# Fifty maxima tiles inside stage one instead of 24, none alone ahead of the loop, and query copies and casts on ScalarE

## The chip, the cores and the metric

The kernel runs on 1 core of one Trainium2 chip. Times are device microseconds of one launch. The kernel before took 4180.21 us, the median of 3 runs (4175.88 to 4180.32).

## What is computed

Two transformer layers over x of 4 sequences of 2048 rows of 256. Layer 0 is causal linear attention (16 heads of 16, features elu + 1) and a ternary linear map; layer 1 is softmax attention without a mask (16 query heads, 4 key and value heads) and a mixture of 8 experts (64 wide, best 2). Cut to what the change touches, with `q`, `k`, `v` already per head:

```python
xn = layernorm(x)
x = x + linear_attention(xn) @ W_out + xn @ ternary(W).T + bias
xn = layernorm(x)
q, k, v = xn @ Wq + bq, xn @ Wk + bk, xn @ Wv + bv
attn = softmax(einsum("bghnd,bhsd->bghns", q, k) / 4)      # HD ** 0.5 = 4
x = x + (einsum("bghns,bhsd->bghnd", attn, v) @ Wo + bo) + experts(xn)
```

## The kernel before, in words

Engines run hand-written orders and meet at semaphores. The four sequences are done one after the other; each has two stages.

**Stage one** goes over 16 tiles of 128 rows as a software pipeline: turn i (from -2 to 17) does the front of tiles i+2 and i+1 (statistics, projections), the linear attention of tile i, and the second layer's projections and experts of tiles i-1 and i-2. TensorE's order in a turn starts at L1193, VectorE's at L876, ScalarE's at L598, GpSimd's at L461. PSUM has 8 banks, `bk_(j, 0..3)` for the tiles of parity j. On VectorE residual_0 (L767) of a turn is followed by statistics (L769, L772), GpSimd's power (L400, L402), normal_x1 (L778); on TensorE follow turn_x1 (L1100), which turns normal_x1's result, and chunk_products (L1050), whose result VectorE masks (L749).

For the softmax attention, queries and keys are kept in q1 and k12 as rows split into bf16 parts (high, middle, low), so that a bf16 product is close to float32. The parts come from VectorE: high_part (L790), rest (L797), middle_part (L805), low_part (L814). The token-major copies are qtok (high by ScalarE, L575; middle by VectorE, L815), ktok (four copies by GpSimd, L449) and qlow (ScalarE). TensorE turns them (query_rows and key_rows, both through L1130) and VectorE (query rows, L857) and ScalarE (key rows, L589) take them out of PSUM.

**Maxima.** The softmax needs a shift per query: the largest score. The scores are computed twice. A maxima tile is (pu, r, c): 128 queries of head pair and query block `pu`, row block r, against 512 keys of block c; its two matmuls (one per side, L1173) fill two banks, and VectorE reduces each to one column of mx (L874 in stage one, L924 in stage two). There are 512 such tiles for a sequence. When all columns of a pu are there, VectorE takes the row maxima (L928), GpSimd splits them into the bf16 parts of qlow (L487 to L491), and shift_rows (L1273, L627) makes them the second operand of the scores.

24 tiles, two each in turns 5 to 16 (`early`), lie inside stage one: slot 0 ahead of chunk_output, slot 1 behind it. After turn 17, 14 tiles (LEAD) run by themselves ahead of the loop, with shift_rows(0) after the ninth and shift_rows(1) after the last. The other 474 go in the loop.

**Stage two** is a loop of 256 steps: 16 groups (query block and key head) of 16 key tiles. A step has two maxima tiles as long as there are any (steps 0 to 236), four pairs of score matmuls (L1248, L1251), two exponentials on ScalarE (L648), and the weighted values of the step before (L1261). shift_rows for the next group's two pairs stand at key tiles 6 and 14. SP issues the loads of x, the store of the stage-one residual and the loads and stores of y.

## Time and profile before

| | |
|---|---|
| median of 3 runs | 4180.21 us (4175.88 to 4180.32) |
| profiled execution, its own time | 4171.41 us |
| its span | 4169.7 us |
| mean granted clock of TensorE | 0.98 |
| busy: TensorE, VectorE, ScalarE, GpSimd | 95%, 85%, 62%, 17% |
| turn of stage one (without, with two maxima tiles) | 18.03 us, 19.39 us |
| a sequence | about 1037 us |

A row of a timeline gives the start from the beginning of the span, the duration, the engine, the line of the kernel, what it writes and reads, the number of instructions merged and, in brackets, the idle time before it with what ended it. PE is TensorE, DVE VectorE, ACT ScalarE, POOL GpSimd. Durations overlap at the ends, as instructions are pipelined; the distance between starts says what one costs in a row of them. TensorE has two levels of granted clock, 1.2 and 2.4 GHz (0.50 and 1.00 in the views).

### The profile page before, as it was taken

How to read it: one execution, taken by the hardware profiler on the slowest of the kernel's cores; microseconds unless marked ns; L12 is line 12 of the kernel's file. 1: busy time of each engine (PE TensorE's matmuls, PEld its weight loads, DVE VectorE, ACT ScalarE, POOL GpSimd, SP SyncE). 2: the span in 40 equal slices, each digit the busy share in tenths (PEclk: the TensorE clock that was granted, in tenths of full speed). 3: DMA queues.
4: the chain of work that ended last, by engine and by line, in shares of the span. 5: the costliest groups of instructions: out<-in, count | busy, mean ns of one | idle time of the engine just before them, and what ended most of it. 6: DMA issues, size and time to landing. Idle time of an engine off the chain costs nothing.

```text
span 4169.7 us, 76467 instructions
## 1 busy us (share of the span) xinstructions
PE 3959.6 (95%) x30854; PEld 1587.1 (38%) x30854; DVE 3537.5 (85%) x6998; ACT 2565.1 (62%) x3330; POOL 720.8 (17%) x1373
## 2 busy tenths in 40 slices
PE   6998999999899899999989989999998998999999
PEld 4663222222566222222256622222226662222222
DVE  5887999996588899999568889999956888999995
ACT  2334777778333477777833347777773335777777
POOL 5451000000354100000045400000004540000000
PEclk9998999999999899999999989999999998999999
DMA  1000000000000000000000000000000000000000
GB/s 49 16 14 16 1 11 1 11 6 1 16 14 14 16 1 11 1 11 6 1 16 15 15 14 1 11 11 1 6 1 16 16 11 13 1 11 11 1 6 6
DMA packets 43408, 42.45 MB, mean 10 GB/s; under 512 B 8112, under 2 KB 42800, under 8 KB 43056
## 3 DMA queue, kind: packets, MB, share of 16 engines
q1 hardware_dynamic: 43056, 37.57, 2.9%
q8 instruction: 244, 4.00, 0.4%
q14 instruction: 108, 0.88, 0.1%
HBM read 20.78 MB, written 16.78 MB: 9 GB/s over the span
## 4 chain that ended last, share of the span: by engine, by line
PE 80%; DVE 15%; ACT 2%; POOL 2%; issue 1%; POOLq 0%; DVEq 0%; ACTq 0%
PE bank L1261 24%; PE bank L1173 15%; PE bank L1248 10%; PE bank L1251 10%; PE bank L1115 3%; DVE am L749 3%; PE bank L1124 3%; DVE mx L924 2%; PE bank L1050 2%; DVE osb L778 2%; ACT am L648 2%; PE bank L1092 1%; PE bank L1306 1%; PE bank L1077 1%; PE bank L1130 1%
## 5 line engine op out<-in xcount | busy, mean ns | idle before, releaser
L924 DVE TENSOR_REDUCE mx<-bank 128x1 f32<-128x512 f32 x3904 | 2424.0, 682 | 59.0 <-PE bank L1173 48.2
L648 ACT ACTIVATE am<-bank 128x1024 f32<-128x1024 f32 x2048 | 1984.7, 1021 | 617.8 <-PE bank L1251 613.0
L1261 PE MATMUL bank<-am,v 128*32 128x512 f32 x8192 | 1094.5, 606 | 2.6 <-ACT am L648 2.6
L1173 PE MATMUL bank<-k,q 64*128 64x512 bf16 x4096 | 811.0, 393 | 106.1 <-DVE mx L924 61.1
L1248 PE MATMUL bank<-q,k 64*128 64x512 bf16 x4096 | 784.4, 380 | 4.7 <-ACT am L648 0.3
L1251 PE MATMUL bank<-q,k 34*128 34x512 bf16 x4096 | 782.9, 379 | 0.0
L1173 PEld LDWEIGHTS bank<-k,q 64*128 64x128 bf16 x4096 | 197.2, 93 | 1234.9 <-DVE mx L924 1123.7
L487 POOL TENSOR_TENSOR qlow<-mmax,minus_one 128x8 bf16<-128x8 f32 x128 | 29.4, 229 | 2541.1 <-DVE mmax L928 2541.1
L1248 PEld LDWEIGHTS bank<-q,k 64*128 64x128 bf16 x4096 | 202.4, 95 | 241.6 <-ACT am L648 93.5
L1251 PEld LDWEIGHTS bank<-q,k 34*128 34x128 bf16 x4096 | 201.2, 95 | 208.2 <-issue 5.3
L1261 PEld LDWEIGHTS bank<-am,v 128*32 128x32 f32 x8192 | 161.4, 108 | 257.2 <-issue 247.6
L749 DVE TENSOR_TENSOR am<-bank,causal 128x512 f32<-128x512 f32 x256 | 158.9, 683 | 89.1 <-PE bank L1050 89.1
L936 DVE RECIPROCAL rden<-bank 128x16 f32<-128x16 f32 x64 | 16.4, 257 | 192.8 <-PE bank L1283 192.8
L449 POOL TENSOR_SCALAR ktok<-am 128x256 bf16<-128x256 bf16 (+1 forms) x256 | 170.2, 692 | 0.0
L1165 PE MATMUL bank<-woe,am 128*128 128x256 f32 x512 | 127.6, 392 | 11.3 <-ACT am L596 5.5
L627 ACT ACTIVATE q<-bank 128x512 bf16<-128x512 bf16 x128 | 76.4, 597 | 89.6 <-PE bank L1273 82.3
L1115 PE MATMUL bank<-wu,xn2T 128*128 128x512 f32 x256 | 130.9, 635 | 0.0
L548 ACT ACTIVATE osb<-bank 128x256 f32<-128x256 f32 x64 | 24.6, 384 | 166.4 <-PE bank L1084 166.4
L1014 PE MATMUL bank<-wqkv,xnT 128*128 128x512 f32 x256 | 126.2, 617 | 0.0
L1124 PE MATMUL bank<-wve,xn2T 128*128 128x512 f32 x256 | 123.3, 605 | 0.0
L874 DVE TENSOR_REDUCE mx<-bank 128x1 f32<-128x512 f32 x192 | 122.3, 675 | 0.0
L508 ACT ACTIVATE xnT<-bank 128x256 f32<-128x256 f32 x64 | 24.6, 384 | 145.4 <-PE bank L997 145.4
(163 smaller groups left out, 3905.3 us busy)
## 6 DMA issues: line engine op xcount, KB each, us to landing
xin<-in_L_attn_x_dram SPq DMA_DIRECT2D x64, 128.0 KB, 2.0
xres_dram<-xn2T SPq DMA_DIRECT2D x64, 128.0 KB, 1.7
yt<-xres_dram SPq DMA_DIRECT2D x16, 512.0 KB, 3.8
out_dram<-yt SPq DMA_DIRECT2D x16, 512.0 KB, 2.9
wqkv<-in_L_attn_W_qkv_dram SPq DMA_DIRECT2D x1, 768.0 KB, 5.1
wu<-in_L_ffn_Wu_dram SPq DMA_DIRECT2D x2, 256.0 KB, 5.0
wve<-in_L_ffn_Wv_dram SPq DMA_DIRECT2D x2, 256.0 KB, 5.5
woe<-in_L_ffn_Wo_dram SPq DMA_DIRECT2D x1, 512.0 KB, 6.0
```

Of the source, the lines that this page charges most:

```text
L449: last = g.tensor_scalar(ktok[j][:, side, :, first:first + (times - 1) * every + 1:every, :], k[i].unsqueeze(2).broadcast_to([P, KV, times ...
L648: a.activation(probs[step % PROBS_RING][:, 2 * pair:2 * pair + 2, :], score_banks(entry), ACT.Exp, scale=HD ** -0.5).then_inc(s["s_read"], 1)
L749: v.tensor_tensor(am_rows[j][:, r, :, :, :], bk_(j, r).rearrange("p (c i q) -> p c i q", c=C, i=2), causal[:].unsqueeze(1).unsqueeze(1).br ...
L924: v.reduce_max(mx[i][:, side, r, c:c + 1], m_bank(entry), AX_X).then_inc(s["m_read"], 1)
L1014: last = mm(bk_(j, 2), xnT[j][:, c, :], wqkv[:, c, D:3 * D], start=c == 0, stop=c == C - 1)
L1115: last = mm(bk_(j, 1), xn2T[j][:, c, :], wu[:, c, :], start=c == 0, stop=c == C - 1)
L1124: last = mm(bk_(j, 2), xn2T[j][:, c, :], wve[:, c, :], start=c == 0, stop=c == C - 1)
L1165: last = mm(bk_(j, 2)[:, 0:D], sT[j][:, c, :], woe[:, c, :], start=c == 0, stop=c == ER // P - 1)
L1173: yield mm(banks_of_sides[side], q1[half, jj, at:at + P], k1[half, jj // 2, c * 512:(c + 1) * 512], start=True, stop=True)
L1248: mm(score_banks(entry)[:, side, :], k1[half, g, key], q1[half, jj, at], start=True, stop=False)
L1251: last = mm(score_banks(entry)[:, side, :], k2[some, g, key], low[some, :], start=False, stop=True)
L1261: last = mm(banks[HB * h:HB * (h + 1), O_BANK, :], v1[:, kc, grp % KV, :], probs[step % PROBS_RING][:, h, :], start=kc == 0, stop=kc == KC ...
```

## The change

- Maxima tiles inside stage one: 4 slots in each of turns 5 to 16 (turn 15's four and turn 16's first two are of the last 512 keys, in strips of 256 and 128 keys over two or four row blocks), and 2 in turn 17: 50. Slots 0 and 1 are ahead of chunk_output, slot 2 between experts_u and to_tokens, slot 3 between project_output and turn_hidden; on VectorE slots 0 and 1 are ahead of gates, slot 2 behind silu, slot 3 at the turn's end, ahead of the next residual_0. Turn 17's two stand first in the turn, each with its row maxima. New waits on `early_read` guard the banks.
- No tiles alone ahead of the loop; both shift_rows stay there. The remaining 462 are spread evenly over steps 0 to 236.
- ScalarE takes over high_part, the middle copy of the queries, the taking of query rows out of PSUM (behind turn_hidden), and the two high copies of the keys; GpSimd keeps two of its four key copies, the first released by part1.
- Key rows use another bank, and in turn 16 stand ahead of experts_v (ScalarE: ahead of tanh_u). Query rows use a bank of the other parity. turn_hidden on ScalarE moves from the next turn's start to the end of its own.
- mx gets two more columns and four buffers.

The diff, cut to its core:

```diff
-LEAD = 14
-SHIFT_LEAD = (8, LEAD - 1)
-EARLY_FROM = 5
-SLOTS = 2
-S_RING, M_RING, PROBS_RING, MAX_RING, Q2_RING = 2, 3, 2, 2, 4
+S_RING, M_RING, PROBS_RING, MAX_RING, Q2_RING = 2, 3, 2, 4, 4
...
+def max_block(pu, r, c):
+    return pu, r, 1, c * 512, 512, c
+LAST_KEYS = {13: [(pu, r, 2, S - 512, 256, 3) for pu in range(2) for r in (0, 2)],
+             14: [(pu, 0, 4, S - 256, 128, 4) for pu in range(2)],
+             15: [(pu, 0, 4, S - 128, 128, 5) for pu in range(2)]}
+EARLY_BY_TURN = {5 + 4 * c + pu: [max_block(pu, r, c) for r in range(RB)] for c in range(2) for pu in range(4)}
+EARLY_BY_TURN.update({13 + pu: [max_block(pu, r, 2) for r in range(RB)] for pu in range(2)})
+EARLY_BY_TURN.update({15: LAST_KEYS[13], 16: LAST_KEYS[14] + [max_block(2, r, 2) for r in range(2)], 17: LAST_KEYS[15]})
+EARLY = [(i, slot) for i in sorted(EARLY_BY_TURN) for slot in range(len(EARLY_BY_TURN[i]))]
+EARLY_TILES = [EARLY_BY_TURN[i][slot] for i, slot in EARLY]
+MAXIMA = [max_block(pu, r, c) for pu in range(2, PUS) for r in range(RB) for c in range(KBLOCKS)
+          if max_block(pu, r, c) not in EARLY_TILES]
 MTILES = len(MAXIMA)
+LAST_OF = {one[0]: m for m, one in enumerate(MAXIMA)}
+FILLED = GROUPS * KC - KC - 3
...
+    def upto_step(n):
+        return min(MTILES, -(-MTILES * n // FILLED))
+    return range(upto_step(step), upto_step(step + 1))
...
+def early_banks(i, slot):
+    a, f = i % 2, (i - 1) % 2
+    if i == TILES + 1:
+        return (((0, 3), (0, 1)), ((0, 0), (1, 3)))[slot]
+    return (((f, 3), (f, 0)), ((a, 3), (a, 0)), ((f, 3), (f, 0)), ((a, 3), (a, 0 if i == TILES else 1)))[slot]
+def early_after(e):
+    mine = early_banks(*EARLY[e])
+    return max([2 * x + 2 for x in range(e) for bank in early_banks(*EARLY[x]) if bank in mine], default=0)
...
+        def key_rows_bank(t):
+            return bk_(t % W, 1) if t < TILES - 1 else bk_((t + 1) % W, 1)
+        def query_rows_bank(t):
+            return bk_((t + 1) % W, 2)
...
+                    k = [part[j][i][:, D:NQK].rearrange("p (h d) -> p h d", d=HD) for i in range(3)]
+                    pool.wait_ge(s["part1"], n)
+                    g.tensor_tensor(carry[:, j:j + 1], minus_half[:], minus_half[:], ALU.mult)
+                    g.tensor_scalar(ktok[j][:, 0, :, 1:8:2, :], k[1].unsqueeze(2).broadcast_to([P, KV, 4, HD]), 1.0, None, ALU.mult)
                     pool.wait_ge(s["part2"], n)
-                    last.then_inc(s["ktok"], 1)
+                    g.tensor_tensor(carry[:, W + j:W + j + 1], minus_half[:], minus_half[:], ALU.mult)
+                    g.tensor_scalar(ktok[j][:, 1, :, 1:6:4, :], k[2].unsqueeze(2).broadcast_to([P, KV, 2, HD]), 1.0, None, ALU.mult
+                                    ).then_inc(s["ktok"], 1)
 
...
-                def query_heads(t):
+                def high_part(t):
+
+                    j, n = t % W, upto(b, t)
+                    act.wait_ge(s["qkv"], n)
+                    a.activation(part[j][0], qkv[j][:, 0:NQK], ACT.Copy).then_inc(s["part0"], 1)
+
...
+                    head = part[j][0][:, D:NQK].rearrange("p (h d) -> p h d", d=HD)
+                    a.activation(ktok[j][:, 0, :, 0:8:2, :], head.unsqueeze(2).broadcast_to([P, KV, 4, HD]), ACT.Copy)
+                    a.activation(ktok[j][:, 1, :, 0:8:4, :], head.unsqueeze(2).broadcast_to([P, KV, 2, HD]), ACT.Copy)
+                def middle_copies(t):
+                    j, n = t % W, upto(b, t)
+                    act.wait_ge(s["part1"], n)
+                    a.activation(qtok[j][:, :, 2:4, :], part[j][1][:, 0:D].rearrange("p (h d) -> p h d", d=HD).unsqueeze(2)
+                                 .broadcast_to([P, H, 2, HD]), ACT.Copy)
...
-                for i in range(-2, TILES + W):
-                    if is_tile(i - 2):
-                        turn_hidden(i - 2)
+                for i in range(-2, TILES + 1):
                     if is_tile(i):
                         turn_keys(i)
                     if is_tile(i + 1):
...
                         copy_x1(i - 1)
                     if is_tile(i + 1):
                         exp_queries(i + 1)
+                    if is_tile(i - 1):
+                        high_part(i - 1)
+                    if is_tile(i + 1):
                         exp_keys(i + 1)
                     if is_tile(i - 1):
-                        query_heads(i - 1)
+                        high_copies(i - 1)
                     if is_tile(i):
                         take_output(i)
                     if is_tile(i - 1):
+                        middle_copies(i - 1)
                         exp_gate(i - 1)
                         query_lows(i - 1)
+                    if i == TILES:
+                        key_rows(i - 1)
+                    if is_tile(i - 1):
                         tanh_u(i - 1)
                     if is_tile(i):
                         turn_output(i)
-                    if is_tile(i - 1):
+                    if is_tile(i - 1) and i < TILES:
                         key_rows(i - 1)
+                    if is_tile(i - 1):
+                        turn_hidden(i - 1)
+                        query_rows(i - 1)
                 def shift_rows(pu):
...
                     dve.wait_ge(s["prj_ps"], n)
                     v.tensor_tensor(qkv[j][:], bk_(j, 0)[:, 0:QKV1 + E], bias1_row[:], ALU.add).then_inc(s["qkv"], 1)
-                def high_part(t):
+                def best_two(t):
                     j, n = t % W, upto(b, t)
                     dve.wait_ge(s["qkv"], n)
-                    v.tensor_copy(part[j][0], qkv[j][:, 0:NQK]).then_inc(s["part0"], 1)
-
-                def best_two(t):
...
+                def row_maxima(pu, done, count):
+                    i = pu % MAX_RING
+                    dve.wait_ge(s[done], count)
+                    dve.wait_ge(s["m2"], b * PUS + pu + 1)
+                    v.reduce_max(mmax[i][:], mx[i][:, :, :, 0:max_columns(pu)], AX_X).then_inc(s["mmax"], 1)
...
-                        high_part(i - 1)
                     if is_tile(i + 1):
                         phi_queries(i + 1)
                     if is_tile(i - 1):
...
                         low_part(i - 1)
                     if is_tile(i + 1):
                         phi_keys(i + 1)
-                    early(i, 0)
+                    if i <= TILES:
+                        early(i, 0)
+                        early(i, 1)
                     if is_tile(i - 1):
                         gates(i - 1)
-                    early(i, 1)
-                    if is_tile(i - 1):
-                        gate_sum(i - 1)
                     if is_tile(i):
                         divide(i)
                     if is_tile(i - 1):
+                        gate_sum(i - 1)
                         silu(i - 1)
+                    early(i, 2)
                     if is_tile(i + 2):
                         statistics_x(i + 2)
                     if is_tile(i - 1):
                         times_v(i - 1)
                     if is_tile(i + 2):
                         normal_x(i + 2)
-                    if is_tile(i - 1):
-                        query_rows(i - 1)
+                    early(i, 3)
...
+                    if has_early(t_ - 2, 3):
+                        pe.wait_ge(s["early_read"], early_entry(b, t_ - 2, 3) + 1)
...
+                    if is_tile(t_ - 3):
+                        pe.wait_ge(s["qa"], n - 3)
...
+                    if slot == 1 and is_tile(i):
+                        pe.wait_ge(s["am"], upto(b, i) * 4)
+                    if early_after(e):
+                        pe.wait_ge(s["early_read"], b * 2 * len(EARLY) + early_after(e))
+                    max_tile(EARLY_BY_TURN[i][slot], [bk_(*one) for one in early_banks(i, slot)], "early_ps")
 
                 for i in range(-2, TILES + W):
+                    if i == TILES + 1:
+                        early(i, 0)
+                        early(i, 1)
...
-                    early(i, 0)
+                    if i <= TILES:
+                        early(i, 0)
+                        early(i, 1)
                     if is_tile(i):
                         chunk_output(i)
-                    early(i, 1)
                     if is_tile(i - 1):
                         experts_u(i - 1)
+                    if i == TILES:
+                        key_rows(i - 1)
+                    early(i, 2)
                     if is_tile(i):
                         to_tokens(i)
                     if is_tile(i - 1):
...
                     if is_tile(i):
                         turn_output(i)
                     if is_tile(i - 1):
+                        if i < TILES:
+                            key_rows(i - 1)
                         query_rows(i - 1)
-                        key_rows(i - 1)
                     if is_tile(i):
                         project_output(i)
+                    early(i, 3)
...
-                pe.wait_ge(s["xres"], (b + 1) * TILES + W)
                 pe.wait_ge(s["v1"], (b + 1) * TILES)
                 pe.wait_ge(s["kt"], (b + 1) * TILES + W)
-                pe.wait_ge(s["early_read"], early_entry(b + 1, 0))
-                for m in range(LEAD):
-                    maxima(m)
-                    if m in SHIFT_LEAD:
-                        shift_rows(SHIFT_LEAD.index(m))
+                pe.wait_ge(s["qa"], (b + 1) * TILES)
+                pe.wait_ge(s["early_read"], early_entry(b + 1, *EARLY[0]))
+                shift_rows(0)
+                shift_rows(1)
+                pe.wait_ge(s["xres"], (b + 1) * TILES + W)
                 for step in range(STEPS):
                     grp, kc = divmod(step, KC)
```

Lines of the diff that carry no sign stand before and after alike.

## Rows read from the trace of the kernel before

**Rows 1.** The page, busy time of each engine, share of the span, instructions
```profile
PE 3959.6 (95%) x30854; PEld 1587.1 (38%) x30854; DVE 3537.5 (85%) x6998; ACT 2565.1 (62%) x3330; POOL 720.8 (17%) x1373
```
**Rows 2.** Timeline of TensorE, a turn without maxima tiles (turns 4 and 5)
```profile
108.60 1.15 PE L1050 MATMUL bank<-phiqx,xn 32*128 32x256 f32 x16
...
126.63 0.71 PE L1050 MATMUL bank<-phiqx,xn 32*128 32x256 f32 x8
```
**Rows 3.** Chain that ended last, turn 13 to turn 14 (start, us, what)
```profile
281.71 1.14 PE bank L1050 x16
...
296.26 0.93 PE bank L1092 x4
297.22 0.43 DVE x L767
...
299.25 1.36 DVE osb L778
...
301.10 1.13 PE bank L1050 x16
```
**Rows 4.** Timeline of TensorE, turn 13, its two maxima tiles
```profile
286.90 0.39 PE L1173 MATMUL bank<-k,q 64*128 64x512 bf16 x2
287.22 1.16 PE L1061 MATMUL bank<-phiqT,state 128*128 128x128 f32 x8
...
289.83 0.39 PE L1173 MATMUL bank<-k,q 64*128 64x512 bf16 x2 [0.44 <-DVE mx L874]
```
**Rows 5.** Timeline of TensorE: last turn_x1, first tile of steps 0 and 3
```profile
337.34 0.38 PE L1100 MATMUL bank<-ident,osb 128*128 128x128 f32 x2
...
372.79 0.61 PE L1173 MATMUL bank<-k,q 64*128 64x512 bf16 x2 [0.24 <-DVE mx L924]
...
383.74 0.39 PE L1173 MATMUL bank<-k,q 64*128 64x512 bf16 x2
```
**Rows 6.** Windows: busy PE, PEld, DVE, ACT, POOL; granted clock; DMA share, GB/s
```profile
351.00:358.00 7.00, 3.52 (x16) 1.82 (x16) 3.92 (x7) 0.52 (x1) 0.00 (x0) 1.00 0.15 51
358.00:382.00 24.00, 15.62 (x70) 3.93 (x69) 20.09 (x34) 5.07 (x6) 1.33 (x6) 0.50 0.10 35
```
**Rows 7.** Timeline of TensorE: two filled steps, two steps without tiles
```profile
1001.26 0.39 PE L1173 MATMUL bank<-k,q 64*128 64x512 bf16 x2
...
1003.75 0.39 PE L1173 MATMUL bank<-k,q 64*128 64x512 bf16 x2
...
1007.73 1.06 PE L1261 MATMUL bank<-am,v 128*32 128x512 f32 x8
1009.71 1.07 PE L1261 MATMUL bank<-am,v 128*32 128x512 f32 x8
```
**Rows 8.** Groups of VectorE from 165 to 300 us (busy, mean ns, idle before)
```profile
L790 DVE CAST am<-qkv 128x320 bf16<-128x320 f32 x7 | 2.3, 326 | 0.2
L815 DVE COPY phiqx<-am 128x512 bf16<-128x512 bf16 x7 | 2.0, 280 | 0.0
```
**Rows 9.** Groups of ScalarE from 165 to 300 us
```profile
L589 ACT ACTIVATE k<-bank 128x1024 bf16<-128x1024 bf16 x7 | 7.2, 1024 | 3.6 <-PE bank L1130 3.6
```
**Rows 10.** Timeline of VectorE, turn 13
```profile
289.10 1.27 DVE L874 TENSOR_REDUCE mx<-bank 128x1 f32<-128x512 f32 x2
290.29 0.14 DVE L822 TENSOR_SCALAR gt<-gt 128x1 f32<-128x1 f32 x1
...
296.20 0.68 DVE L857 COPY q<-bank 128x1024 bf16<-128x1024 bf16 x1
```
**Rows 11.** Timeline of VectorE, turn 16, its low part
```profile
341.71 0.48 DVE L814 TENSOR_TENSOR am<-qkv,am 128x320 bf16<-128x320 f32 x1
```
**Rows 12.** Timeline of all engines: a row maximum and GpSimd's last part of it
```profile
359.41 0.19 DVE L928 TENSOR_REDUCE mmax<-mx 128x8 f32<-128x32 f32 x1
...
360.27 0.23 POOL L491 TENSOR_TENSOR qlow<-mrest,minus_one 128x8 bf16<-128x8 f32 x1
```
**Rows 13.** Two lines of VectorE over the run: duration min/median/max, first and last start
```profile
L797 DVE TENSOR_TENSOR qkv<-qkv,am x64: 470/472/493, 59.3 to 3447.0; 128x320 f32<-128x320 f32 x64
...
L778 DVE TENSOR_SCALAR osb<-x,mv,rstd x64: 411/1350/1354, 51.1 to 3442.7; 128x256 f32<-128x256 f32 x64
```

More of the change, by code:

```diff
@@ L1166, in project_hidden, with max_tile @@
                     last.then_inc(s["y1_ps"], 1)
-                def max_tile(pu, r, c, banks_of_sides):
-                    (qt, jj), at = divmod(pu, HPAIRS), pu // HPAIRS * QB + r * P
-                    for side in range(2):
-                        half = slice(side * HALF, (side + 1) * HALF)
-                        yield mm(banks_of_sides[side], q1[half, jj, at:at + P], k1[half, jj // 2, c * 512:(c + 1) * 512],
-                                 start=True, stop=True)
+                def max_tile(tile, banks_of_sides, done):
+                    pu, r, rows, key, wide, column = tile
+                    qt, jj = divmod(pu, HPAIRS)
+                    for i in range(rows):
+                        at = qt * QB + (r + i) * P
+                        for side in range(2):
+                            half = slice(side * HALF, (side + 1) * HALF)
+                            last = mm(banks_of_sides[side][:, i * wide:(i + 1) * wide], q1[half, jj, at:at + P],
+                                      k1[half, jj // 2, key:key + wide], start=True, stop=True)
+                            if i == rows - 1:
+                                last.then_inc(s[done], 1)
@@ L1233, in maxima @@
                     pe.wait_ge(s["m_read"], m_entry(b, "max", m, 1) + 1)
[L1234 to L1235 removed]
+                    max_tile(MAXIMA[m], [m_bank(m_entry(b, "max", m, side)) for side in range(2)], "m_ps")
                 def scores(step, pair):
```

128 lines of the change are left out of this document (60 added, 68 removed).

## The prediction

> **What bounds the kernel now.** I read the page first: TensorE is busy nearly throughout, VectorE not far behind [rows 1]. Such shares average over two stages, so I then read the chain of waits over one full turn of stage one, the timelines of the engines there, the same for the passage into stage two, and the loop.
>
> A turn of stage one without maxima takes 18.03 us (126.63 − 108.60) [rows 2]; one with two maxima tiles takes 19.39 us (301.10 − 281.71) [rows 3]. In the latter the chain runs through TensorE from chunk_products (L1050) to project_output (L1092), then into VectorE's residual_0 (L767), and 3.88 us later (301.10 − 297.22), through the statistics, GpSimd's power and normal_x1, to the next chunk_products. So residual_0 is on the path: whatever makes it start late lengthens the turn. TensorE also stands 0.44 us before its second tile, waiting for VectorE's reduction of the first [rows 4].
>
> Between the stages there is a hole. From turn_x1 of the last tile (337.34) to the first tile of the loop (372.79) it is 35.45 us [rows 5], and in the greater part of it TensorE waits for VectorE's reductions of the 14 tiles alone ahead of the loop; the granted clock is half (1.2 GHz) from 358 to 382 [rows 6]. In the loop a step with two tiles takes 2.49 us (1003.75 − 1001.26), an empty one 1.98 us (1009.71 − 1007.73) at its quickest [rows 7]; TensorE is the bound there.
>
> **The change, part by part**, for one sequence of four. Tiles: 24 + 14 + 474 before, 50 + 0 + 462 after.
>
> *Copies off VectorE.* L790 (0.33 us), L815 (0.28) and the query rows L857 (0.68) leave it [rows 8, 10]. ScalarE gets them, with two key copies of its own; its query-row copy is priced by the key rows of equal shape, 1.02 us [rows 9]. GpSimd keeps two of its four key copies, the first of them released earlier. ScalarE is the least used of the three and most of its copies come while it would wait. Cover: the new cast (high_part) sits where VectorE needs it next, so the 0.33 us isn't all won; query_rows stands ahead of the next turn's turn_keys copy, which TensorE needs only some 3.9 us after residual_0. If that cover went, each tenth would be a tenth of a turn. I take zero for ScalarE, bounded by −0.3 (a copy gone from the path) and +0.5 us a turn (one such copy in it).
>
> *Turns 5 to 14: two more tiles each.* I follow the chain. TensorE from L1050 to L1092 took 14.40 us (the chain shows 14.55, since it starts a line where the one before ends). The second tile no longer waits for the first's reduction, as it has banks of its own: −0.44, and about 0.07 of hand-over. Slot 2 adds 0.32 us, the start-to-start of a tile (287.22 − 286.90) [rows 4], and I estimate 0.1 for the change of operand kind. So L1092 starts after 14.31. Slot 3 comes 0.95 after it (L1092 to L767 is 0.96 in the chain). Now the new wait: in VectorE's order slot 3's two reductions stand ahead of residual_0. They start when the tile is there, 0.39 + 0.05 later, and take 1.19 us (290.29 − 289.10) [rows 10]. Residual_0 starts 16.9 us after L1050, where it was 15.51 (297.22 − 281.71). Then the 3.88 us as before: **20.8 us a turn, +1.4**. This cost doesn't hang on how full VectorE is; it is the order. It comes nine times (the intervals from turn 5 to 14): +12.6. Bounds: +0.5 (TensorE alone, below) and +2.8 (VectorE late, below). The other new waits of TensorE on a reduction (before turn_x, turn_x1, the ternary product, turn_hidden) find it done by this schedule: zero, and were one of them late, it would be behind slot 3 and so in the same 1.4.
>
> Is VectorE late beyond that? It reached its query-row copy at 296.20, 14.5 after L1050 [rows 10]. Ahead of that point it gains one pair (slot 2, +1.19; slots 0 and 1 were there as its two), loses about 0.3 of copies, and 0.3 of its waits close up: about 15.1, against 15.7 when slot 3 arrives. Some half a microsecond of slack.
>
> *Turns 15 and 16's start.* Turn 15's four tiles are narrow ones of several matmuls, 512 columns to a bank as before, so their reductions are priced alike. Here no state addition follows, residual_0's chain is shorter, and part of the delay is covered: +2.1 in all for both intervals.
>
> *The passage.* Now counted from 337.34. The low part ended at 342.19 [rows 11]. VectorE then has six slots of 1.19 (7.1), the gates and gate_sum (about 1.2), silu and the product with their short waits (1.6), two row maxima (0.4), and about 0.6 where slot 0 of turn 17 waits for the bank that turn 16's slot 3 has just been read from. Then the second pair's way through GpSimd and back: 1.1 us from a row maximum to the last of three operations (360.27 + 0.23 − 359.41) [rows 12], of which 0.2 is counted, and 0.4 for the transposes. Sum 12.2 us from 342.2, so about 354.4; at half clock some of TensorE's parts, and tanh behind the key rows on ScalarE, cost 0 to 2 us more. I take 355.3, 18.0 us after turn_x1 in place of 35.45: **−17.4**. Queued behind the new waits on TensorE are shift_rows and the loop alone; the last residual and its DMA come after the row maxima but hold only the loop's start, and are done by then. SP's queue is not passed by anything.
>
> *The loop.* 12 tiles fewer. The two tiles of a step cost 2.49 − 1.98 = 0.51 [rows 7], so 0.255 each: −3.1. Bounds: nothing (ScalarE's two exponentials catch up) and −12 × 0.32 = −3.8. The deadlines hold: pair 2 is complete by step 3, pair 31 by step 236, used at step 238, as before.
>
> *The clock.* Steps 0 to 2 took 10.95 us (383.74 − 372.79) [rows 5] against 7.5 at full clock. I don't know whether the loop starts slow again, as turns 16 and 17 stay thin: I keep the 3.4 us in (no gain); the other end is −3.4.
>
> **Sum** a sequence: +12.6 + 2.1 − 17.4 − 3.1 = −5.8; four: **−23 us**. The profiled execution took 4171.4 us, so it would take 4148; the median shown is 8.8 us above it, at 4180.2, and the forecast goes by the median: **4157 us**.
>
> **A rule against the change.** Two-input work of VectorE beside GpSimd's appears unslowed: L797, with both inputs in SBUF, has 470 to 493 ns over all 64, though GpSimd's two_heads often starts beside it; L778, with one tensor, goes from 411 to 1350 ns beside GpSimd's state addition [rows 13]. The change starts a GpSimd key copy at part1, beside low_part (L814), which has two SBUF inputs. The Trainium skill, GPSIMD Engine Reference, Key points, has both kinds contending, since the two engines share their way into SBUF. By that rule low_part would wait for the copy's end, about half a microsecond; by row L797 it doesn't. Either fits the slack; it counts in the rival below.
>
> **Rivals.**
> *TensorE alone bounds the turn* (0.12): if residual_0's wait is covered, a turn is 18.03 + 4 × 0.32 + about 0.6 for three changes of kind and hand-over, 19.9, +0.5 and not +1.4: nine turns, four sequences, −32 more: 4125. Against it stands the order itself.
> *The loop starts at full clock* (0.12): −3.4 × 4 more, 4143. For it: full clock held until 358, past the new start [rows 6]; against it: the thin turns ahead.
> *The passage saves little* (0.15): the key rows, tanh and the last slots wait on one another at half clock, and 12 us are saved, not 17.4: +21, 4178, no measurable change.
> *Slower: VectorE's queue is the bound* (0.11). It is late at slot 3 in every turn. Price: low_part and normal_x each slowed as L778 is, by 0.94 us; less 0.5 of slack, +1.4 a turn, +50 in all, 4207. It decides from +0.65 a turn beyond my forecast (5.8 / 9), so from VectorE 1.15 us later than I have it.
> *The change not doing what it says* I don't count: the tiles are in the code and their number adds up.
>
> **How the numbers follow.** 0.50 for the forecast. Its own range is 4138 to 4175 (ScalarE's and the passage's bounds). The range takes in the clock, most of TensorE alone, and the slower case to about half its price: 4118 to 4192. About 0.2% (8 us) is what a measurement of this kernel can tell from no change. Faster: nearly all of the forecast, TensorE alone and the clock, a little of the third case: 0.72. Same 0.17, slower 0.11.
>
> **What would show it.** Right: turns 6 to 13 near 20.8 us, VectorE in slot 3's reductions as the last releaser ahead of residual_0, an idle of TensorE of about a microsecond before turn_x1, no run of lone maxima tiles, the loop begun some 18 us after the last turn_x1. Wrong: turns under 20.2 or over 21.4, VectorE waiting for ScalarE's part0, GpSimd's copies stretching L814's successor, or the loop's start still more than 23 us behind.

## The result and the profile after

The kernel after takes 4125.22 us (median of 4 runs, 4118.19 to 4131.21) against 4178.05 us (4172.28 to 4180.32) of the kernel before in the same session: ratio 0.9875, interval 0.9851 to 0.9899. It is faster by 53 us. The forecast was 23 us faster, with a range of 4118 to 4192.

The profiled execution is one of the slower ones of after, 4131.19 us. Its page, busy time of each engine, answers to [rows 1]:

```profile
PE 3939.3 (95%) x30982; PEld 1580.9 (38%) x30982; DVE 3458.9 (84%) x6806; ACT 2714.4 (66%) x3650; POOL 645.1 (16%) x1309
```

VectorE lost 79 us of busy time and ScalarE gained 149; the shares of TensorE and VectorE are as before. They say nothing of where the time went, so the chain that ended last is read next, over one full turn of after (turn 13's end to the next one's; start, us, what). It answers to [rows 3]:

```profile
270.48 1.35 DVE osb L838
271.83 0.04 issue
271.88 0.44 PE bank L1166 x2
272.32 1.13 PE bank L1112 x16
...
286.72 0.92 PE bank L1156 x4
287.64 0.37 PE bank L1246 x2
288.01 0.06 DVE mx L917
288.07 0.54 issue
288.61 0.68 DVE mx L917
289.29 0.34 DVE x L827
...
290.65 0.55 POOL rstd L431
291.20 0.03 issue
291.23 1.35 DVE osb L838
292.59 0.04 issue
292.63 0.44 PE bank L1166 x2
```

The turn is 20.75 us (292.63 − 271.88), where it was 19.39. From project_output (L1156) the chain goes through slot 3's tile (L1246), through its two reductions on VectorE (L917), and only then to residual_0 (L827). VectorE was waiting for the tile, as its timeline says (start, us, idle before in brackets):

```profile
288.00 1.29 DVE L917 TENSOR_REDUCE mx<-bank 128x1 f32<-128x512 f32 x2 [0.43 <-PE bank L1246]
289.21 0.41 DVE L827 TENSOR_TENSOR x<-x,bank 128x256 f32<-128x256 f32 x1
```

So it was not late, and what it adds is the order alone. The wait that this puts on TensorE shows ahead of turn_x1. TensorE's timeline of after: that wait, then the last turn_x1 of the stage, the loop's first tile, and the first tile of step 3. The last three answer to [rows 5]:

```profile
292.63 0.44 PE L1166 MATMUL bank<-ident,osb 128*128 128x128 f32 x2 [1.18 <-DVE osb L838]
...
352.21 0.44 PE L1166 MATMUL bank<-ident,osb 128*128 128x128 f32 x2 [0.48 <-DVE osb L838]
...
369.72 0.39 PE L1246 MATMUL bank<-k,q 64*128 64x512 bf16 x2
...
377.24 0.39 PE L1246 MATMUL bank<-k,q 64*128 64x512 bf16 x2
```

The passage is 17.51 us (was 35.45), and steps 0 to 2 take 7.52 us (were 10.95). The windows of after (length, busy PE, PEld, DVE, ACT, POOL, granted clock, DMA share, GB/s) answer to [rows 6]:

```profile
358.00:365.00 7.00, 4.41 (x31) 2.32 (x32) 6.37 (x15) 2.34 (x5) 1.81 (x4) 1.00 0.00 0
365.00:369.50 4.50, 4.49 (x30) 3.44 (x31) 3.20 (x7) 0.97 (x2) 1.33 (x6) 0.62 0.00 0
369.50:377.50 8.00, 7.19 (x60) 2.00 (x61) 7.41 (x13) 6.70 (x8) 0.00 (x0) 1.00 0.45 150
```

Half clock (1.2 GHz) shows for only a few microseconds ahead of the loop, and the loop begins at 2.4 GHz. Before, it stood at 1.2 GHz from 358 to 382. At the end of the passage two paths tie. TensorE's last projection of stage one (L1235, at the low clock) ends where its shift_rows (L1357) begin, and the last of GpSimd's three operations on the second pair's row maxima lands at 369.34 (369.11 + 0.23). TensorE's timeline of after, then GpSimd's:

```profile
365.83 3.33 PE L1235 MATMUL bank<-woe,am 128*128 128x256 f32 x8
368.99 0.80 PE L1357 MATMUL bank<-ident_b,qlow 128*128 128x128 bf16 x8
...
369.11 0.23 POOL L520 TENSOR_TENSOR qlow<-mrest,minus_one 128x8 bf16<-128x8 f32 x1
```

The account of one sequence, from starts in the two traces (us, before → after; the first sequence's, but for steps 3 to 236, which are the mean of the four). The second row is the two intervals from turn_x1 of turn 14 to that of turn 16:

| stretch | before | after | difference | forecast |
|---|---|---|---|---|
| turns 5 to 14, nine intervals | 174.45 | 186.76 | +12.3 | +12.6 |
| turns 15 and 16 | 36.68 | 38.83 | +2.15 | +2.1 |
| last turn_x1 to the loop's first tile | 35.45 | 17.51 | −17.9 | −17.4 |
| steps 0 to 2 | 10.95 | 7.52 | −3.4 | 0 |
| steps 3 to 236 | 624.8 | 621.2 | −3.6 | −3.1 |
| sum | | | −10.5 | −5.8 |

Four sequences give −42; the stretches between sequences add 1.1 (82.07 → 83.16 over the three of them), and a few tenths each come at the start and the end of a sequence; the two spans differ by 40.2 (4169.7 → 4129.5). The other 12.6 of the 53 are in which execution was profiled: before's was 6.6 us under its median (4171.41 against 4178.05), after's 6.0 over (4131.19 against 4125.22). Two runs of after took 4118.19 and 4119.24 us at a mean granted clock of 0.996, the two others 4131.19 and 4131.21 at 0.992. The faster runs of after are those with the higher clock, and the traces of the experiments show where the clock differs.

### The profile page after: what moved, and what is told of

Read it like the earlier page. It is cut to its first block, busy times and chain, and to the rows that moved or that the text cites. A ratio compares the mean times of both kernels' runs of the same rounds, so it can differ in the third digit from the quotient of the medians.

```text
span 4129.5 us, 76887 instructions
## 1 busy us (share of the span) xinstructions
PE 3939.3 (95%) x30982; PEld 1580.9 (38%) x30982; DVE 3458.9 (84%) x6806; ACT 2714.4 (66%) x3650; POOL 645.1 (16%) x1309
## 4 chain that ended last, share of the span: by engine, by line
PE 85%; DVE 8%; ACT 3%; POOL 2%; issue 2%; POOLq 0%; DVEq 0%; ACTq 0%
PE bank L1345 24%; PE bank L1246 15%; PE bank L1332 10%; PE bank L1335 10%; PE bank L1076 3%; PE bank L1181 3%; PE bank L1190 2%; ACT am L708 2%; DVE mx L917 2%; PE bank L1174 2%; DVE osb L838 2%; PE bank L1066 2%; PE bank L1112 2%; PE bank L1123 2%; PE bank L1127 2%
## 5 line engine op out<-in xcount | busy, mean ns | idle before, releaser
L917 DVE TENSOR_REDUCE mx<-bank 128x1 f32<-128x512 f32 (+2 forms) x4096 | 2550.0, 683 | 106.1 <-PE bank L1246 99.5
L1246 PE MATMUL bank<-k,q 64*128 64x512 bf16 (+2 forms) x4224 | 789.6, 380 | 40.0 <-DVE mx L917 22.8
L1246 PEld LDWEIGHTS bank<-k,q 64*128 64x128 bf16 x4224 | 197.0, 93 | 1153.0 <-DVE mx L917 1065.4
L1235 PE MATMUL bank<-woe,am 128*128 128x256 f32 x512 | 132.8, 404 | 8.8 <-ACT am L648 2.7
L543 ACT ACTIVATE phiqT<-bank 128x256 f32<-128x256 f32 x64 | 24.6, 384 | 129.5 <-PE bank L1066 129.5
L1235 PEld LDWEIGHTS bank<-woe,am 128*128 128x128 f32 x512 | 95.7, 197 | 31.0 <-ACT am L648 18.8
L488 POOL TENSOR_TENSOR am<-am,g 128x512 f32<-128x512 f32 x64 | 66.7, 1042 | 225.6 <-DVE am L896 225.6
L1174 PE MATMUL bank<-w,xn2T 128*128 128x392 f32 x256 | 99.6, 513 | 1.9 <-ACT xn2T L585 1.9
```

Of the source, the lines that this page charges most:

```text
L917: v.reduce_max(mx[pu % MAX_RING][:, side, r:r + rows, column:column + 1] if rows == 1 else mx[pu % MAX_RING][:, side, r:r + rows, column], ...
L1174: last = mm(bk_(j, 0)[:, 0:QKV1 + E], xn2T[j][:, c, :], w1[:, c, :], start=c == 0, stop=c == C - 1)
L1235: last = mm(bk_(j, 2)[:, 0:D], sT[j][:, c, :], woe[:, c, :], start=c == 0, stop=c == ER // P - 1)
L1246: last = mm(banks_of_sides[side][:, i * wide:(i + 1) * wide], q1[half, jj, at:at + P], k1[half, jj // 2, key:key + wide], start=True, stop ...
```

## The experiments

The lines of code are those of after, unless the kernel before is named. They ran in three sessions, in which the kernel before took 4176.55 (a_again, a_defer, a_lead14, b_fill), 4178.18 (a_bfill, a_defer_bfill, a_two_slots, a_query_rows_back) and 4172.26 us (the other four); a difference in us between two sessions is good to a few us, and the ratios are to the kernel before of the same session.

### After once more

The kernel after, unchanged.

> The changed kernel as it is, timed on this chip to have its spread. Both theories: -1.0 to -1.4% against the kernel before. The clock theory: the times lie in groups some 4 us apart, and a run's time falls as its mean granted clock rises, since stretches at 1.2 GHz at the three boundaries between sequences (end of loop to the first turns) come longer or shorter; profile: turns 5 to 14 at 20.75 us, steps 0 to 3 in 7.3 us. The rival (only work counts): times within 3 us of each other, whatever the clock.

4128.84 us (4127.44 to 4132.84), ratio 0.9887 (0.9872 to 0.9902); before took 4176.55 in that session. Runs at clock 0.994, 0.993, 0.993 and 0.992, the slowest at the lowest. The turn is 20.75, steps 0 to 2 take 7.4. In its trace the three stretches between sequences (last projection of one to first turn_x1 of the next) take 29.01, 24.80 and 26.41 us, where the profile of after had 30.25, 26.45 and 26.46.

### Slot 3's reductions behind residual_0

```diff
@@ VectorE's order, at the head of a turn
                     if is_tile(i - 1):
+                        early(i - 1, 3)
                         normal_x1(i - 1)
@@ at its end
-                    early(i, 3)
+                    if i == TILES:
+                        early(i, 3)
```

> Changed kernel, on VectorE alone slot 3's two reductions stand behind the next turn's residual_0, statistics and chunk_state, ahead of normal_x1. The order theory (residual_0 waits for these reductions): residual_0 starts 1.6 us earlier, and the reductions fall where VectorE would wait for GpSimd's power and its state addition; turn 19.6 to 19.9 us in place of 20.75, idle of TensorE ahead of turn_x1 gone or under 0.3 us; 10 turns, four sequences: -35 to -46 us against the changed kernel. The rival (VectorE is full, whatever the order): turn 20.6 to 20.9, within 6 us.

4096.79 us (4096.00 to 4098.37), ratio 0.9807 (0.9794 to 0.9821), 32 us under a_again, where I expected 35 to 46. The turn is 19.65 us, −1.10. The turns are worth 10.7 us a sequence, 43 in all; 11 of it are lost between the sequences, whose three stretches take 91.5 us together and 80.2 in a_again. VectorE's timeline of this kernel, the same place in a turn:

```profile
281.95 0.42 DVE L827 TENSOR_TENSOR x<-x,bank 128x256 f32<-128x256 f32 x1
...
283.47 0.76 DVE L799 TENSOR_TENSOR osb<-bank,head_rows 128x256 f32<-128x256 f32 x2 [0.41 <-PE bank L1099]
284.14 1.28 DVE L917 TENSOR_REDUCE mx<-bank 128x1 f32<-128x512 f32 x2
285.34 0.41 DVE L838 TENSOR_SCALAR osb<-x,mv,rstd 128x256 f32<-128x256 f32 x1
```

and TensorE's, where turn_x1 has no idle ahead of it any more:

```profile
285.34 0.38 PE L1059 MATMUL bank<-ident,xn 128*128 128x128 f32 x2
285.80 0.44 PE L1168 MATMUL bank<-ident,osb 128*128 128x128 f32 x2
```

The reductions now fill the time in which residual_0's statistics are with GpSimd. A second thing comes with it: normal_x1 (L838) takes 0.41 us and not 1.34. It starts at 285.34, 1.03 us behind the start of GpSimd's state addition (284.31, 1.27 us long), where in after it started 0.07 behind it (291.23 and 291.16). The gain doesn't hang on this, as a_three_slots below loses the idle too with normal_x1 still at 1.35 us. That the place of slot 3's reductions sets the turn of after is shown. The price of the order is 1.10 us a turn, since behind it TensorE's own work is the bound, at 19.65: it is busy for 20.04 of the 20.30 us from 265.50 to 285.80.

### Three slots in four of the turns

```diff
+for i in (7, 8, 11, 12):
+    EARLY_BY_TURN[i] = EARLY_BY_TURN[i][:3]
```

> Changed kernel, slot 3 left out in four turns (7, 8, 11, 12; the four tiles go into the loop, 466 there). The order theory: only those four turns get shorter, by slot 3's 1.4 us each, to 19.3 us, and the loop gains 4 x 0.26: -4.6 us a sequence, -18 us. The fullness theory (two tiles of the four cost 2.0 us together, as the run with two slots shows, so each half): -1.0 a turn, -3 a sequence, -12 us.

4113.65 us (4111.80 to 4114.47), ratio 0.9859 (0.9844 to 0.9874), 12 us under a_again by the ratios. That is the rival's number, but the trace parts the two: the four turns lose 1.5 us each, and the five with slot 3 in this stretch nothing. Turns and loop give −18 us, as the order theory has it, and the stretches between sequences 3.4 more than in a_again. Starts of turn_x1 on TensorE in this kernel:

```profile
169.00 0.44 PE L1168 MATMUL bank<-ident,osb 128*128 128x128 f32 x2 [1.18 <-DVE osb L840]
...
188.24 0.44 PE L1168 MATMUL bank<-ident,osb 128*128 128x128 f32 x2
...
207.49 0.44 PE L1168 MATMUL bank<-ident,osb 128*128 128x128 f32 x2
```

A turn without slot 3 is 19.25 us and its idle of 1.18 is gone; the others stay at 20.75. Slot 3 costs 1.5 us in after's order, of which its TensorE time is 0.3 to 0.4. The four tiles cost about 0.35 us each in the loop (steps 3 to 236 +1.4 in a sequence, the mean of four).

### The ScalarE part alone

The copies, casts and banks as in after, the maxima as in before: two slots a turn, 14 tiles alone, two tiles a step. The two slots of a turn lie side by side, as in after, and not around chunk_output, so this is the copies and the new banks together.

```diff
-EARLY_BY_TURN = {5 + 4 * c + pu: [max_block(pu, r, c) for r in range(RB)] for c in range(2) for pu in range(4)}
...
+EARLY_BY_TURN = {5 + n: FIRST[2 * n:2 * n + 2] for n in range(len(FIRST) // 2)}
+LEAD = 14
```

> The ScalarE part alone: copies and cast on ScalarE as in the change, but the maxima as before (24 tiles, two in each of turns 5 to 16, in slots 0 and 1 side by side, 14 alone ahead of the loop, two a step). My chain: TensorE from chunk_products to project_output 13.9 us, residual_0 at 15.0, turn 18.9 us against 19.39, so -0.5 x 9 a sequence, about -18 us; passage and loop as before, clock low there as before. Rival (ScalarE's copies put a wait of 0.3 us or more into the turn): turn 19.2 us or more, at most -7 us, and turns without maxima over 18.03 us.

4152.53 us (4149.24 to 4154.99), ratio 0.9941 (0.9926 to 0.9956). The turn is 18.77 us, 0.61 under before's 19.38, and turns 15 and 16 take 35.99 (36.68). About half of the whole gain is this part; I had it inside the turn as −0.51 (the wait of 0.44 and 0.07) and zero for ScalarE; the 0.61 is not parted between copies and banks. The passage (34.4 to 36.0 us) and steps 0 to 2 (10.4) are as slow as before. From 18.77 to 20.75 the two further slots cost 1.98 us a turn; the forecast had 1.9.

### Query rows back on VectorE

```diff
@@ ScalarE
-                        query_rows(i - 1)
@@ VectorE, ahead of early(i, 3)
+                    if is_tile(i - 1):
+                        query_rows(i - 1)
```

> Changed kernel with one copy undone: VectorE takes the query rows out of PSUM again (0.68 us), ahead of slot 3's reductions. The order theory: VectorE waits 0.43 us for slot 3's tile anyway, so residual_0 comes 0.1 to 0.3 us later, turn 20.85 to 21.05, +4 to +11 us. The fullness theory (each microsecond of VectorE is a microsecond of the turn): +0.6 us a turn, +22 to +25 us.

4138.33 us (4129.38 to 4143.40), ratio 0.9911 (0.9896 to 0.9926). The turn is 20.83 us, only 0.08 longer: VectorE had 0.43 us of wait ahead of slot 3 for a copy of 0.69. The nine turns of four sequences account for 3 us of the 9.5 by which it is over a_again, and the passage, 0.5 us longer, for 2. In its trace steps 0 to 2 take 10.1 us in two of the four sequences (granted clock 0.66 in the first, against 1.00 where they take 7.4); this run can't part the rest of the total further.

### The cast back on VectorE

```diff
@@ ScalarE
-                    if is_tile(i - 1):
-                        high_part(i - 1)
@@ VectorE, behind with_biases(i - 1)
+                        high_part(i - 1)
```

> Changed kernel with the high cast back on VectorE. The order theory: VectorE has waits of 0.43 us ahead of slot 3's tile and 0.33 us ahead of L817 to lose, the turn stays within 0.1 us of 20.75 and the total within 5 us. The contention row: GpSimd's two_heads then meets the middle cast again (1.0 us) and not rest (1.26 us now), so VectorE's sum hardly moves. The fullness theory: +0.25 us a turn, +9 to +12 us.

4139.26 us (4137.81 to 4139.47), ratio 0.9919 (0.9904 to 0.9935). The turn stays at 20.75. Inside it, `rest` is again 0.47 us and the middle cast 1.01, in place of 1.26 and 0.30 (see the last section). The total is 10 us over a_again nevertheless, and all of that is outside the turns: each stretch between sequences takes 30.4 us, 11 more over the three, and the clock is 0.989. With a_query_rows_back this speaks against the fullness theory: VectorE gets a copy more, and the turn hardly moves.

### Fourteen tiles alone ahead of the loop again

```diff
+LEAD = 14
...
+                for m in range(LEAD):
+                    maxima(m)
                 for step in range(STEPS):
```

The same two lines stand in the orders of TensorE and of VectorE; the 448 others are spread evenly.

> Changed kernel with the loop's first 14 tiles put alone ahead of the loop again (448 in the loop). Work alone: passage +14 x 1.19 = +16.7 us, loop -14 x 0.26 = -3.6 us, +13 a sequence, +52 us. The clock theory adds: the granted clock falls to 1.2 GHz in this stretch, tiles at 1.39 us apart for most of it (+2) and steps 0 to 3 take 10.6 us and not 7.3 (+3.3): +18 a sequence, +73 us.

4198.01 us (4192.92 to 4201.40), ratio 1.0049 (1.0033 to 1.0064), 69 us over a_again. Work alone was to cost 52, with the clock 73. In a sequence the passage, here counted to the loop's first scores, takes 36.5 us (17.9), steps 0 to 2 10.1 (7.4), steps 3 to 236 616.8 (621.2): +18.6, +2.7, −4.3, together +17.0, four times 68. Windows of this kernel, the tiles alone and the first steps:

```profile
374.00:390.00 16.00, 6.49 (x26) 1.24 (x26) 15.14 (x26) 0.00 (x0) 0.66 (x3) 0.59 0.20 66
390.00:401.00 11.00, 10.21 (x60) 2.67 (x60) 8.56 (x15) 5.81 (x6) 0.66 (x3) 0.67 0.00 0
```

TensorE is busy for 6.49 of 16 us while VectorE reduces, and the clock goes to 1.2 GHz for most of that stretch and into the loop. Alone, this shows that the 14 tiles carry the slow start, and not yet that the clock does.

### Before with TensorE kept busy in its lead

The kernel before, with a matmul of 256 columns behind 12 of the 14 tiles. Its result is overwritten.

```diff
+                pe.wait_ge(s["osb1"], b * GROUPS + 1)
                 for m in range(LEAD):
                     maxima(m)
+                    if m not in SHIFT_LEAD:
+                        mm(banks[:, O_BANK, 0:D], ones[:], wqkv[:, 0, 0:D], start=True, stop=True)
```

> Kernel before, with one float32 matmul of 256 columns (its result is overwritten) behind 12 of the 14 tiles ahead of the loop, where TensorE waits. The clock theory: the granted clock stays at 2.4 GHz, the lead falls from 19.6 to 17 us, steps 0 to 3 from 10.6 to 7.3 us: -5 to -6 us a sequence, -20 to -25 us in all. The rival (the clock costs nothing that lies on the path): within 4 us of the kernel before.

4156.45 us (4149.92 to 4157.89), ratio 0.9947 (0.9932 to 0.9962): work was added, and the kernel is 20 us faster. Windows of this kernel over the lead and the first steps:

```profile
358.00:372.00 14.00, 11.15 (x48) 4.25 (x46) 13.93 (x26) 0.60 (x1) 1.33 (x6) 1.00 0.23 75
372.00:380.00 8.00, 6.70 (x54) 2.23 (x58) 8.00 (x14) 5.43 (x7) 0.00 (x0) 1.00 0.01 2
```

With TensorE busy for 11.15 of 14 us the clock stays at 2.4 GHz where before had 1.2 [rows 6]. Counted from score to score, steps 0 to 2 take 7.39 us in every sequence (10.6 to 10.8), the passage is 1.6 shorter, the turns are the same: 4 × 4.9 is just under 20. With that the price of the clock in the lead is shown, apart from the tiles.

### After with TensorE kept busy at a sequence's start

Sixteen such matmuls in a sequence, in turns −1 to 1, where TensorE waits for the first tiles.

```diff
+                pe.wait_ge(s["osb1"], b * GROUPS + 1)
...
+                    if i == 0:
+                        fill(3, banks[:, O_BANK, :])
...
+                    if i in (-1, 0):
+                        fill((5, 2)[i + 1], banks[:, O_BANK, :])
...
+                    if i == 1:
+                        fill(5, bk_(1, 2))
...
+                    if i == -1:
+                        fill(1, banks[:, O_BANK, :])
```

> Changed kernel with 16 float32 matmuls of 256 columns a sequence, their result overwritten, where TensorE waits in turns -1 to 1 of each sequence. The clock theory: the stretches at 1.2 GHz between the end of the loop and the first turns vanish or shrink, from the loop's last projection to the first turn_x1 24 to 25 us in each sequence (25 to 30 before), the runs lie closer together and the median falls by 5 to 15 us. The rival (the scatter between runs has another cause, such as the DMAs): the same median within 4 us and the same scatter.

4109.27 us (4108.33 to 4111.98), ratio 0.9838 (0.9825 to 0.9852), some 20 us under a_again, more than I expected. All three stretches between sequences take 24.8 us. First two windows of the kernel after, from the end of its first sequence:

```profile
1048.00:1058.00 10.00, 6.82 (x20) 3.78 (x18) 2.20 (x7) 1.18 (x3) 1.79 (x3) 0.66 0.17 55
1058.00:1068.00 10.00, 7.22 (x47) 4.61 (x47) 4.91 (x12) 2.53 (x7) 2.68 (x4) 0.67 0.04 13
```

and two of this kernel there:

```profile
1044.00:1052.00 8.00, 7.42 (x34) 5.27 (x34) 2.04 (x6) 1.80 (x6) 1.72 (x3) 1.00 0.20 67
1052.00:1060.00 8.00, 7.32 (x61) 4.62 (x61) 4.83 (x12) 2.30 (x8) 3.11 (x6) 1.00 0.06 16
```

The stretches are 24.8 us at 2.4 GHz throughout and up to 30.5 with falls to 1.2 GHz; three of them make up to 17 us. This is where a_cast_back got its 10 us, and where the traces of after and a_again, one and the same kernel, differ. Kernels without the fillers whose stretches all took 30 us (a_defer, a_cast_back) have clock 0.989 to 0.990.

The stretches between sequences aren't the whole of it. From the first to the second turn_x1 of a sequence it is 17.98 us here in all four, and 19.5 to 20.9 in a_again; the granted clock of after is 0.71 from 1079 to 1090, though TensorE is busy for all of these 11 us. Of the 18.7 us between the spans of a_again and this kernel, 9.0 lie in that first interval, 5.9 between sequences and 3.6 ahead of the very first turn_x1. That is why the gain is more than I expected: I had looked only as far as the first turn_x1.

### Both: the order mended and the start filled

> The same matmuls in the kernel with slot 3's reductions behind residual_0. By the clock theory 4080 to 4090 us, as its three boundaries show 30.5 us each and 5 of them are to be had back; by the rival 4097 us, as without.

4068.79 us (4064.81 to 4070.69), ratio 0.9739 (0.9725 to 0.9752). The edits of a_defer and a_bfill together bring 60 us over a_again, where apart they brought 32 and 20. I had expected 4080 to 4090. The excess fits the start: a_defer alone had all its stretches between sequences at 30.5 us, and here they are 24.8, which is 17; the intervals from first to second turn_x1 give 12 more, which I had left out again. Steps 0 to 2 take 10.1 us in the first and last sequence and 7.4 in the two others.

### And the passage filled as well

Six more such matmuls a sequence, in the last two turns.

```diff
                     if i == TILES:
+                        fill(1, bk_(0, 1))
                         key_rows(i - 1)
...
+                        pe.wait_ge(s["kt"], upto(b, TILES - 1) + W)
+                        fill(2, bk_(0, 1))
```

> The kernel with slot 3's reductions behind residual_0 and matmuls at the sequences' starts, with six more of them where TensorE waits in turns 16 and 17. The clock theory: the passage's stretch at 1.2 GHz goes too, steps 0 to 3 in 7.4 us in all four sequences (7.4 and 10.1 without), mean clock 1.00, 4060 to 4067 us. The rival (whether steps 0 to 3 are slow isn't set by TensorE's work in turns 16 and 17): some sequence at 10 us still, 4068 us as without.

4065.34 us (4064.56 to 4067.70), ratio 0.9744 (0.9731 to 0.9757). I expected 7.4 us for steps 0 to 2 in all four sequences; it came in three, and the first had 10.12. By the ratios the two versions can't be told apart. Both beat before by 2.6% and after by about 1.4%.

### Two tiles a step in place of an even spread

```diff
-    return range(upto_step(step), upto_step(step + 1))
+    return range(min(2 * step, MTILES), min(2 * step + 2, MTILES))
```

> Changed kernel, the 462 tiles two a step in steps 0 to 230, none after (not spread over 237). If the loop's time follows the number of tiles alone, as I had it: steps 3 to 237 within 1 us a sequence and the same total within 4 us. The rival (the spreading gives room for VectorE, which is full in steps of two tiles): steps 3 to 237 longer by 2 us or more, +8 us or more in all.

4126.74 us (4122.69 to 4128.28), ratio 0.9892 (0.9877 to 0.9907), against 0.9887 for a_again. Steps 3 to 236 take 619.6 us, 1.5 less than spread, in each of the four sequences; I had said within 1. The totals are the same by the ratios, as the stretches between sequences take 84.0 us here and 80.2 in a_again. So the even spread gives no room: it costs 1.5 us a sequence in the loop. The trace says more on the loop. Steps 3 to 230 have two tiles each, as in before, and yet take 3.1 us less than before's (606.9 against 610.0); steps 231 to 236, empty here, take 2.0 us less for their 12 tiles.

## Why the prediction was right or wrong

**The order on VectorE: right.** "Residual_0 starts 16.9 us after L1050", a turn of 20.8: it is 20.75, through the chain as written, with VectorE waiting 0.43 us for slot 3, where I had "some half a microsecond of slack". The mark of an idle of about a microsecond ahead of turn_x1 came out at 1.18. a_defer and a_three_slots show that this order is the cause.

**The copies off VectorE: right.** ScalarE's query rows take 1.02 us, as priced, and moving them back changes the turn by 0.08. With its banks the part is worth 0.61 us a turn where I had 0.51. The tenth is not parted between the two.

**The passage: right, a little short.** 17.5 us for 18.0. From the end of VectorE's low part to the loop it is 12.5 us, where I had 12.2. No tile runs alone any more, and VectorE is busy for 6.37 of the 7 us from 358.

**The loop: near in its sum, wrong in its make-up.** Steps 3 to 236 gained 3.6 us where I had 3.1, inside the bounds. But I had them as 12 tiles at 0.255, and a_two_a_step takes them apart. The 12 tiles taken out of full steps give 2.0 (0.17 each), and steps with the same two tiles as before give 3.1, which no term of my sum had and whose cause no run shows; the even spread, which I priced at nothing, takes 1.5 back. That these add up to nearly my number is luck. The four tiles that a_three_slots puts back cost 0.35 each, above my upper bound of 0.32.

**The clock: here the prediction failed.** The step is "I don't know whether the loop starts slow again, as turns 16 and 17 stay thin: I keep the 3.4 us in (no gain)". The 3.4 us went, in every sequence of the profile (3.3 to 3.4 in each): 13.4 of the 17 us by which the span gained more than forecast (40.2 against 23). The rest is small terms, as means of the four sequences 0.7 in the passage, 0.5 in the loop and 0.2 in the turns, 5.6 in all, with 1.1 between the sequences and some 0.9 elsewhere against them. So the rival "the loop starts at full clock", at 0.12, is what happened. What I weighed against it, "the thin turns ahead", was not compared with a number: before's tiles alone had TensorE busy for 15.62 of 24 us at 1.2 GHz [rows 6] and waiting for reductions between one tile and the next; after has no such stretch, and its window of 4.50 us ahead of the loop has TensorE busy for 4.49. That no tiles run alone was to be seen in the diff and the rows together. b_fill prices the clock in the lead by itself: a gain of 20 us for extra work.

Over all the traces, steps 0 to 2 are slow (10.0 to 10.95 us) in all 12 sequences with unfilled tiles alone ahead of the loop (before, a_lead14, a_two_slots), and in 5 of the 40 without such tiles. So full clock was the better forecast, though not a sure one. That after came out with all four at full clock has some luck in it: its clock falls too, ahead of the loop (0.62 from 365.00 to 369.50), and is back at 2.4 GHz when the loop starts. In a_query_rows_back a fall lies in steps 0 to 2 themselves, in two sequences of four.

**The median: a second miss, not priced at all.** I added 8.8 us for the gap between the profiled execution and the median of before, and took it as constant. It is not: before's median now lies 6.6 us over its profiled execution and after's 6.0 under its own. That made the other 12.6 us of the 53. The two quicker runs of after have the higher mean clock, and a_bfill shows what the clock at a sequence's start can do (24.8 against up to 30.5 us, three times, and 17.98 against up to 21.1 in the interval behind). That this is what parts the four runs of after is likely but not shown, as only one of them has a trace.

**The contention: the rule holds, my row was misread.** I took L797's 470 to 493 ns [rows 13] as "unslowed". In the kernel before that addition starts just ahead of GpSimd's two_heads; in after it starts behind it. VectorE's timeline of after, turn 13 first and turn 16 last, where GpSimd has no two_heads:

```profile
276.99 1.26 DVE L852 TENSOR_TENSOR qkv<-qkv,am 128x320 f32<-128x320 f32 x1
...
278.32 0.30 DVE L860 CAST am<-qkv 128x320 bf16<-128x320 f32 x1
...
355.85 0.49 DVE L852 TENSOR_TENSOR qkv<-qkv,am 128x320 f32<-128x320 f32 x1 [0.33 <-ACT am L603]
```

and GpSimd's timeline beside it:

```profile
276.87 1.04 POOL L466 TENSOR_TENSOR phiqx<-phiqT,odd_even 128x512 f32<-128x512 f32 x1
...
278.70 0.52 POOL L475 TENSOR_TENSOR carry<-minus_half 128x1 f32<-128x1 f32 x1 [0.80 <-DVE am L860]
```

In the kernel before `rest` started at 286.54 and two_heads at 286.63. In after two_heads starts 0.12 us ahead, `rest` takes 1.26 us in place of 0.49 and ends 0.34 after it; the cast behind it is back from 1.01 to 0.30. This is what the Trainium skill says (GPSIMD Engine Reference, Key points): instructions of VectorE with two SBUF inputs contend with GpSimd's. The trace agrees, with 1.26 against 0.49. The place where I looked for it, low_part, is unslowed at 0.48, and it is GpSimd's L475 beside it that stretches, 0.52 us for a column. VectorE's sum hardly moved (1.26 + 0.30 against 0.47 + 1.01), so nothing in the time rests on it; the other rivals (TensorE alone, VectorE's queue, a passage that saves little) did not come.

**Open.** What makes steps 0 to 2 slow in some sequences of a_defer_bfill, a_query_rows_back and a_defer_all_fill (10.1 us, beside 7.4 in others of the same run) is settled in part: the clock is low in these very steps. Windows of a_defer_all_fill over steps 0 to 2 of its first and its second sequence:

```profile
354.30:364.40 10.10, 9.33 (x53) 2.14 (x52) 7.20 (x12) 6.09 (x7) 0.00 (x0) 0.66 0.35 114
1364.80:1372.20 7.40, 6.61 (x53) 1.73 (x53) 7.01 (x12) 6.04 (x7) 0.00 (x0) 1.00 0.46 154
```

Why the fall comes in the first and not in the others, which have the same instructions, is open; which idle of TensorE sets it off was not isolated. How much of a single total belongs to such a fall can't be said to better than some 3 us a sequence. Open too is what makes steps 3 to 230 of a_two_a_step 3.1 us shorter than before's.

## What to carry to other kernels

Work put in a gap of one engine costs by its place in the other engine's order: slot 3 costs 1.5 us a turn with its reductions ahead of the instruction that heads the chain, and 0.4 behind it (19.65 − 19.25). Where the tensor engine is thinly used, price the stretch behind it at both levels of the clock, and try filler work before moving real work: it brought 20 us in each of two places here, and nothing that the ratios can tell in a third (a_defer_all_fill). Ahead of a comparison of two totals that differ by a few tenths of a per cent, look at the mean granted clock of each run and split the trace by stretch.

## What the runs showed of the hardware

- Added matmuls made two kernels faster: TensorE busy for 11.15 of 14 us kept 2.4 GHz where 6.49 of 16 us (a_lead14) had fallen to 1.2. In the kernel after, windows with TensorE busy for 6.82 and 7.22 of 10 us, at a sequence's start, have 0.66 and 0.67, and one with 11.00 of 11 us right behind has 0.71.
- The same program has low stretches between some of its sequences and not between others (30.25 us in after and 24.80 in a_again, of one kernel). Its runs lie up to 13 us apart (4118.19 at a clock of 0.996, 4131.21 at 0.992); with the fillers at the start they lie 3.7 us apart in a_bfill and 5.9 in a_defer_bfill. a_defer, without them, has 2.4, so a small scatter alone shows nothing.
- Between VectorE and GpSimd the one that starts second is stretched in these pairs: `rest` 0.49 → 1.26 us behind two_heads (1.04), and in a_cast_back, where `rest` starts first, it takes 0.47 and two_heads 1.28, with the next cast at 1.01.
- The cast on ScalarE, 320 columns from SBUF, takes 0.47 us. The Trainium skill (ScalarE: Activation LUTs, What ACT_TABLE_LOAD costs) has 186 ns and 0.833 ns a column for one with immediate operands, an estimate of 0.45; the trace agrees.
